# A Mamba layer and an expert-choice layer on one core: expert block by stages, last stage by groups of batches, and an earlier softplus copy

## The edit

Three parts, by stage.

**State loop and prologue.** ScalarE's softplus copy stands ahead of `evacuate(OUT)` in its step. `w_out` is centred over the 128 output channels on VectorE in the prologue (four instructions), which makes the mean of `O` over its channels zero.

```diff
+                if is_at(m, 0):
+                    pe.wait_ge(centred, 4)
...
+                        if not last:
+                            softplus(n + 1)
                         if not first:
                             evacuate(OUT, n - 1, 1 - par, no)
-                        if not last:
-                            softplus(n + 1)
...
+            nc.vector.tensor_reduce(w_mean[:], w_out[:], AX.X, ALU.add).then_inc(centred, 1)
+            dve.wait_ge(centred, 1)
+            nc.vector.tensor_scalar(w_mean[:], w_mean[:], 1.0 / DM, None, ALU.mult).then_inc(centred, 1)
+            dve.wait_ge(centred, 2)
+            for c in range(2):
+                nc.vector.tensor_scalar(w_out[:, c, :], w_out[:, c, :], w_mean[:, c:c + 1], None, ALU.subtract).then_inc(centred, 1)
```

```diff
+            XF = 4
+            LP = N // (CH * E)
...
-            xf = sb("xf", [P, 2, CH, DM], c=c)
-            hT = sb("hT", [P, GP, N], c=c)
+            xf = sb("xf", [P, XF, CH, DM], c=c)
...
-            tp, lp, yp = ps("tp3", [P, N], c), ps("lp3", [P, N], c), ps("yp3", [P, N], c)
+            tp, lp, yp = ps("tp3", [P, 2, N], c), ps("lp3", [P, N], c), ps("yp3", [P, N], c)
...
-            LAST = range(PAIRS - GP, PAIRS)
+            EARLY = (PAIRS - 1) // 3
+
+            def hT(n):
+
+                return xhT[:, 2 * n:2 * n + 2, 0:S]
...
+                def residual(g):
+                    pool.wait_ge(x_back[2 * g // G4], 16)
+                    for n in range(GP * g, GP * g + GP):
+                        pool.wait_ge(on_ready, n - GP + 1)
+                        gx = X[:, CH * n:CH * n + CH, :].rearrange("p (b c) d -> p b c d", c=2)
+                        nc.gpsimd.tensor_tensor(gx, gx, O[:, 2 * n:2 * n + 2], ALU.add).then_inc(x_ready, 1)
...
-                for half in range(2):
-                    pool.wait_ge(x_back[half], 16)
-                    with pool.Fori(half * PAIRS // 2, (half + 1) * PAIRS // 2) as n:
-                        pool.wait_ge(on_ready, CH * n + CH)
-                        gx = X[:, bass.ds(CH * n, CH), :].rearrange("p (b c) d -> p b c d", c=2)
-                        nc.gpsimd.tensor_tensor(gx, gx, O[:, bass.ds(2 * n, 2)], ALU.add).then_inc(x_ready, 1)
+                for g in range(1, G4):
+                    residual(g)
...
+                def scaled(n):
+                    act.wait_ge(ro_ready, n // GP + 1)
+                    for t in range(CH * n, CH * n + CH):
+                        o = O[:, t // 2, t % 2, :]
+                        ins = nc.scalar.activation(o, o, ACT.Copy, scale=rstdo[:, t:t + 1])
+                    ins.then_inc(on_ready, 1)
...
+                inverse_o(1)
+                for n in range(GP, 2 * GP):
+                    scaled(n)
+                for n in range(PAIRS):
+                    g = n // GP
+                    turned(n)
+                    if n % GP == 2 and g < G4 - 1:
+                        nc.scalar.preload_act_table_set(LOG_EXP)
+                        inverse_x(g + 1)
+                        if g < G4 - 2:
+                            inverse_o(g + 2)
+                    if g < G4 - 2 and n % GP > 1:
+                        first = GP * (g + 2) + 2 * (n % GP - 2)
+                        scaled(first)
+                        scaled(first + 1)
+                    if n % 3 == 2:
+                        for h in range(FH):
+                            gelu(n // 3, h)
+                    if n > 3 and n % 3 == 1:
+                        evacuate(n // 3 - 1)
+                evacuate(EARLY - 1)
+                for m in range(EARLY, PAIRS):
+                    gelu(m, 0)
+                    if m > EARLY:
+                        evacuate(m - 1)
+                    gelu(m, 1)
+                    if m == EARLY:
+                        act.wait_ge(soft, 2)
+                        nc.scalar.activation(L[:], L[:], ACT.Exp).then_inc(exp_done, 1)
+                evacuate(PAIRS - 1)
...
-                norm_o(0)
...
+                dve.wait_ge(ro_ready, 1)
+                dve.wait_ge(x_back[0], 16)
+                for t in range(GT):
+                    nc.vector.scalar_tensor_tensor(X[:, t, :], O[:, t // 2, t % 2, :], rstdo[:, t:t + 1], X[:, t, :],
+                                                   ALU.mult, ALU.add).then_inc(x0_ready, 1)
                 statistics_x(0)
...
-
-
-                norm(LAST[2], 0)
-                take_logits(LAST[0])
-                norm(LAST[3], 1)
-                for n in LAST[1:]:
-                    take_logits(n)
-                dve.wait_ge(lp_free, PAIRS)
+                norm(0)
+                norm(1)
+                statistics_o(1)
+                norm(2)
+                norm(3)
+                statistics_o(2)
+                for n in range(GP, PAIRS):
+                    g = n // GP
+                    if n % GP == 0:
+                        statistics_x(g)
+                    norm(n)
+                    if n % 3 == 1:
+                        products(n // 3 - 1)
+                    if n == LP + 1:
+                        take_logits(0)
+                    if n == GP + 1:
+                        statistics_o(3)
+                    if n == GP:
+                        dve.wait_ge(masks_ready, 2 + GB)
+                        nc.vector.tensor_copy(pick_b[:], mask_b[:].unsqueeze(2).broadcast_to([P, GB, P])).then_inc(copied, 1)
+                products(EARLY - 1)
+                take_logits(1)
...
+                products(EARLY)
...
-                    if r < GP - 1:
-                        products(LAST[r + 1])
+                rounds = CAP // 8
+                for r in range(rounds):
+                    products(EARLY + 1 + r)
                     for g in range(GROUPS):
...
+                products(EARLY + 1 + rounds)
...
+                for m in range(EARLY + 2 + rounds, PAIRS):
+                    products(m)
...
-                def body(g):
-                    for k in range(GP):
-                        n, par = GP * g + k, k % 2
-                        logits(n, k)
-                        gate_up(n, k)
-                        if k < 3:
-                            turn(n + 1, 1 - par)
-                        down(n)
-                        if k == 3:
-                            turn(n + 1, 1 - par)
...
-                turn(0, 0)
-                groups(pe, body)
-                logits(LAST[0], 0)
-                for k in range(1, GP):
-                    turn(LAST[k], k % 2)
-                    logits(LAST[k], k)
-                gate_up(LAST[0], 0)
-                down(LAST[0])
-                gate_up(LAST[1], 1)
...
+                turn(0)
+                for n in range(PAIRS):
+                    if n + 1 < PAIRS:
+                        turn(n + 1)
+                    logits(n)
+                    if n % 3 == 2:
+                        for h in range(FH):
+                            gate_up(n // 3, h)
+                    if n and n % 3 == 0:
+                        down(n // 3 - 1)
+                for m in range(EARLY, PAIRS):
+                    gate_up(m, 0)
+                    if m > EARLY:
+                        down(m - 1)
+                    gate_up(m, 1)
+                    if m == EARLY + 1:
+                        turn_scores()
+                    if m == PAIRS - 2:
+                        slots()
+                down(PAIRS - 1)
```

```diff
+    GT, CHUNKS = 2 * GB, GB // 2
+    AE = 2
+    ON_DVE, ON_POOL, ON_ACT = 0, 1, 2
...
+        def dve_tiles(g):
+
+            return 3 if g < G4 - 1 else 2
...
+        def tiles_of(g, chunk):
+
+            first = GT * g + 4 * chunk
+            return range(first, first + dve_tiles(g)), range(first + dve_tiles(g), first + 4)
...
+                pe.wait_ge(put_pool, n + 1)
...
+            nc.scalar.preload_act_table_set(LOG_EXP)
...
+            for n in range(B):
+                places(n)
+                g, i = (n - 11) // GB, (n - 11) % GB
+                if g >= 0:
+                    if i == 0:
+                        inverse(g)
+                    elif 1 <= i < 1 + CHUNKS:
+                        norm(g, i - 1)
+            inverse(G4 - 1)
+            for chunk in range(CHUNKS):
+                norm(G4 - 1, chunk)
...
+                nc.vector.tensor_scalar(put[:, n % 2, ON_DVE, :], row_t[:], slot_ib[:, ON_DVE, n:n + 1],
+                                        slot_wb[:, ON_DVE, n:n + 1], ALU.is_equal, ALU.mult).then_inc(put_dve, 1)
...
+            mine = [t for g in range(G4) for chunk in range(CHUNKS) for t in tiles_of(g, chunk)[0]]
+            places(0)
+            places(1)
+            for n in range(B):
+                finish(n)
+                g, i = (n - GB) // GB, n % GB
+                if g >= 0:
+                    if i == 0:
+                        variance(g)
+                    elif i >= 2:
+                        if i == 2:
+                            offset(g)
```

(34 more changed lines are left out.)

437 lines of the change are left out of this document (190 added, 247 removed).

## The computation

```python
# first layer: x + Mamba(LN(x)), inner width 256, 16 states a channel
u, x_gate = split(LN(x) @ in_proj_w);   u = silu(conv3(u) + conv_b)
delta, b, c = split(u @ x_proj_w);      delta = softplus(delta @ dt_proj_w + dt_proj_b)
h_t = exp(delta_t * a) * h_(t-1) + delta_t * b_t * u_t;   y_t = h_t . c_t
O = ((y + u * D_param) * silu(x_gate)) @ out_proj_w
x = x + LN(O)
# second layer: expert choice, 16 experts, width 256
t = LN(x)
scores = softmax(t @ gate_w.T)                     # over the experts
topk_w, topk_idx = top_k(scores.transpose, 32)     # each expert takes 32 tokens of each batch
out[token] += topk_w * expert(t[token])            # gelu(t Wg) * (t Wu) @ Wd, scattered back
out += shared(t)                                   # gelu(t Ws_g) * (t Ws_u) @ Ws_d, for all tokens
x = x + LN(out)
```

## Where the time went without the edit

| | us |
|---|---|
| median of 3 runs | 1434.86 |
| lowest and highest run | 1434.44, 1435.26 |
| the profiled execution | 1435.4 |
| span of its trace | 1433.7 |

### Profiler output for the unedited kernel

How to read it: one execution, slowest core, us unless ns; L and a number is a source line. 1 busy time by engine, 2 the same in 40 slices (tenths; PEclk the granted TensorE clock), 3 DMA queues, 4 the chain that set the end, 5 groups by cost and what they waited for, 6 DMA issues and landing times. The chain is left out here.

```text
span 1433.7 us, 16092 instructions
## 1 busy us (share of the span) xinstructions
PE 1091.7 (76%) x4121; PEld 506.5 (35%) x4128; DVE 1131.4 (79%) x1515; ACT 885.9 (62%) x1572; POOL 898.3 (63%) x463
## 2 busy tenths in 40 slices
PE   4667868867877877778778775368886889999791
PEld 2312222222222222222222221145564346666791
DVE  6589999999999999999999899876758952222486
ACT  3667667566667667667657665234442866666894
POOL 0299999999999999999999999521102730000003
PEclk9978898899889889999998987779977999999896
DMA  5644844843843853853753764200000001111004
GB/s 155 149 108 99 178 93 87 176 97 80 177 105 74 176 116 69 170 113 81 161 124 79 153 128 108 70 0 1 1 0 22 0 1 45 33 44 33 0 0 117
DMA packets 48434, 122.76 MB, mean 86 GB/s; under 512 B 5776, under 2 KB 20880, under 8 KB 42256
## 3 DMA queue, kind: packets, MB, share of 16 engines
q1 hardware_dynamic: 46816, 121.01, 37.9%
q10 hardware_dynamic: 1584, 1.36, 0.3%
HBM read 83.55 MB, written 5.24 MB: 62 GB/s over the span
## 5 line engine op out<-in xcount | busy, mean ns | idle before, releaser
L551 POOL TENSOR_TENSOR states<-b_dup,dup 128x1024 f32<-128x1024 f32 x256 | 596.4, 2356 | 65.5 <-DMA dup<-dd 62.3
L638 DVE TENSOR_TENSOR_SCAN da<-da,states 128x1024 f32<-128x1024 f32 x160 | 359.5, 2283 | 35.0 <-ACT da L393 26.3
L393 ACT ACTIVATE da<-dup,decay 128x510 f32<-128x510 f32 x512 | 327.4, 673 | 11.1 <-DVE states L638 11.1
L291 PE MATMUL yp<-states,fold 128*64 128x512 f32 x1024 | 277.6, 668 | 15.3 <-DVE states L570 9.1
L530 POOL TENSOR_TENSOR states<-states,X 128x1024 f32<-128x1024 f32 x96 | 226.0, 2354 | 30.8 <-DVE states L638 29.2
L638 DVE TENSOR_TENSOR_SCAN states<-da,states 128x1024 f32<-128x1024 f32 x96 | 218.7, 2278 | 8.2 <-ACT da L393 7.0
L570 DVE TENSOR_TENSOR states<-da,X 128x1024 f32<-128x1024 f32 x160 | 192.5, 1203 | 0.0
L1570 POOL TENSOR_TENSOR X<-X,xhT x4 | 12.0, 2993 | 250.4 <-DVE xhT L1550 250.4
L389 ACT ACTIVATE da<-zeros 128x4 f32<-128x4 f32 x177 | 31.0, 175 | 191.3 <-DVE states L570 190.7
L291 PEld LDWEIGHTS yp<-states,fold 128*64 128x64 f32 x1024 | 69.1, 151 | 211.5 <-issue 195.5
L1428 DVE TENSOR_TENSOR hx<-glx,upx 128x512 f32<-128x512 f32 x64 | 41.3, 684 | 126.6 <-ACT glx L1393 118.2
(11 more groups left out here) (184 smaller groups left out, 1781.2 us busy)
## 6 DMA issues: line engine op xcount, KB each, us to landing
b_dup<-bc_rows SPq DMA_DIRECT2D x32, 1024.0 KB, 9.6
dup<-dd SPq DMA_DIRECT2D x128, 256.0 KB, 11.0
X<-bc_rows SPq DMA_DIRECT2D x64, 512.0 KB, 10.3
out<-X SPq DMA_DIRECT2D x4, 1024.0 KB, 5.2
wg<-in_wgT SPq DMA_DIRECT2D x16, 128.0 KB, 2.1
wu<-in_wuT SPq DMA_DIRECT2D x16, 128.0 KB, 2.1
wd<-in_wdT SPq DMA_DIRECT2D x16, 128.0 KB, 2.3
bc_rows<-bcf SPq DMA_DIRECT2D x16, 64.0 KB, 1.6
```

What stands on the lines that cost most here:

```text
L291: last = nc.tensor.matmul(yp[64 * i:64 * i + 64, :], fold[:], states[:, (2 * step + i) % RING, s, :], start=False, stop=(q == 3 and s == S ...
L393: ins = nc.scalar.activation(factors[:, s, :].rearrange("p (b t) -> p b t", b=2)[:, :, 1:S], src[:, :, 1:S], ACT.Exp, scale=decay[:, col:c ...
L551: nc.gpsimd.tensor_tensor(states[:, i % RING], b_dup[:, par, s0:s0 + SPI, :], dup[:, par, 1, h, g, :].unsqueeze(1).broadcast_to([P, SPI, N ...
L638: nc.vector.tensor_tensor_scan(to.rearrange("p s t -> p (s t)"), factors.rearrange("p s t -> p (s t)"), ring.rearrange("p s t -> p (s t)") ...
```

## Expected

VectorE and GpSimd nearly fill the state loop, hand-overs bound the experts' first block, an uncovered tail ends the kernel. Savings of 9.5 + 15.5 + 6 = 31 us from 1435.4 give 1404.4, forecast as 1404, range 1389 to 1421.

## Measured

The edit saved 2.3% of the run time.

The changed kernel takes 1401.7 us (median; 1397.45 to 1406.63) where the kernel before takes 1434.7: a ratio of 0.9772, 95% interval 0.9753 to 0.9791. The forecast was 1404. The total is right; its three terms are not, and they offset each other: the loop gained more than its upper bound (11), the block less than its lower bound (8), the last stage almost twice its term.

A forecast was written before the change was run, and what follows sets the result against it.

The forecast's parts named there:

- its three terms: Whole kernel: state loop saves 9.5 us, experts' first block 15.5, last stage 6.
- the cap of 0.88: State loop: a pair gains its wait at L579, at most about 0.88 us, as next decays stand behind OUT's evacuation.
- The term for the short waits (7.7): State loop: the eleven pairs without waits of about 2.2 us gain their whole waits, 7.7 us together.
- the second rival: State loop doesn't shorten: the wait reappears at the next pair's first decays; 1413.5 us, chance 0.10.
- shift along unchanged: State loop: VectorE's wait at the next pair's start hangs on its gate after L579, so it moves along.
- the walk of the first phase: Experts' first block: following the engines' orders, VectorE has 46 us of work and some 30 of waits; scores at 1024.
- the charge of 6 for the clock: Experts' first block: 6 us charged for TensorE's lower granted clock after repeated waits of two or three us.
- The third rival: Experts' first block: clock stays at 1.2 GHz through the first phase, costing 24 us; 1422 us, chance 0.15.
- VectorE's 2.6 of a group: Last stage's loop: VectorE's cost above ScalarE's 2.2 us a group; last matmul 12 us later, bounds 6.6 and 18.
- tensor_scalar waits a whole instruction: Last stage: VectorE's normalization is held for a whole GpSimd instruction, 1.20 us instead of 0.26 for one tile.
- The fourth rival's point, 2.65: Last stage: GpSimd's placement decides the loop from 2.65 us, when 32 batches lose 34 us; 1440 at 2.7, chance 0.05.
- VectorE's waits for GpSimd, which were to stay under 20 us: Last stage: the forecast called itself wrong if these waits exceed 20 us.

The follow-up runs named there:

- swap: The kernel before with only the softplus copy moved ahead of OUT's evacuation: 1423.28 us, ratio 0.9912.
- experts: The kernel before with only the new experts' first block and the centring of w_out: 1425.88 us, ratio 0.9942.
- fill: The changed kernel with matmuls of ident by ident added where TensorE waited in the block's first phase: 1395.07 us, ratio 0.9716 to before.
- best: The changed kernel with those added matmuls, more ahead of the logits of pairs 3, 7 and 8, and the last loop's additions on VectorE: 1394.68 us.
- scatter: The kernel before with only the new last stage: 1421.1 us, ratio 0.9908.
- place2: The changed kernel with the last stage's second placement back on VectorE, GpSimd only adding: 1404.02 us, ratio 0.9771 to before.
- whole: The changed kernel itself, run again beside its parts: 1402.25 us, ratio 0.9775 to before.
- adds_dve: The changed kernel with the last stage's loop additions moved from GpSimd to VectorE: 1401.41 us, ratio 0.9758 to before.
- final: The changed kernel with added ident matmuls, ScalarE's scalings of groups 2 and 3 one pair later, last loop's additions on VectorE: 1384.43 us, ratio 0.9660 to before.

## Review

### Why the prediction came out as it did

**Loop: forecast 9.5, measured 12.25 (12.3 in `swap`).** The mechanism held, and so did the cap of 0.88 for one kind of pair: those with slow softplus matmuls waited 2.2 at L579, and now the scan behind it waits 1.3 for decays behind OUT's evacuation. But they are not the same pairs, and five instead of three. The term for the short waits (7.7) was too large: of 0.53 to 0.83 a pair, 0.33 comes back at the next scan, by another step than the one weighed (the buffer that L574 frees, not OUT's evacuation). Listed pair by pair for pairs 1 to 14 the new waits are 9.4 us of the 14.2, which is the second rival in part. What made up for it was not in the sum: the waits at the pairs' starts fell from 24.6 to 19.9, where the forecast had them shift along unchanged. Together these make 9.5 of the 12.25; some 1.2 more are short waits and the first pair, and 1.5 lie in no wait of VectorE's. Why the waits at the starts fell stays open; in `swap` the granted clock is no higher around the short ones (0.90 to 0.94 beside most waits of 0.99 to 1.17, 1.00 beside those of 2.0 to 2.5).

**Prologue: right.** The centring takes 1.05 us off a wait of 1.66 and costs nothing.

**Block: forecast 15.5, measured 6.7 (9.4 in `experts`).** The step that failed is the walk of the first phase. Its head is right: the first norm begins 13.6 us after the block's start (13.3 forecast), the first logits 25.5 (26.7); a scalar_tensor_tensor takes 0.27 (0.24). From the scores to the slot indices it took 28.25 (29). But the scores came at 113.8, where the walk had 102 and the charge of 6 for the clock, which the forecast put on top, makes 108. That charge was about right: the matmuls of `fill` give back 7.0 us (3.9 against `experts`). What the walk missed is ScalarE's order: the scalings stand ahead of the Gelus and of the next turned tiles, and moving them gives another 5.0 on top of `fill`, where the forecast had nothing. VectorE shows it too: it waits 6.4 us for each of the five early products (31.8 in all), where 5 was walked. So some 5.7 of the 8.8 missed lie ahead of the scores. The other 3 lie behind: the gather starts 60.7 after the scores (59 forecast), and gather and experts take 239.2 instead of 237.9, where 0.5 less was forecast; that is within what they vary by from kernel to kernel. The third rival, TensorE at 1.2 GHz through the phase, didn't come: it said 24 us; the clock was 0.74 on average, and the matmuls of `fill` gave back 4 to 7.

The Trainium skill (TensorE: Matmul & The Clock Gate, What's actually happening) says that the throttled state is the default and activity releases it. The trace agrees: the same stretch has 0.74, 0.92 and 1.00 in the changed kernel, `fill` and `best`, and what differs is work put into waits.

**Last stage: forecast 6, measured 11.5 (11.8 in `scatter`).** The loop grew by 7.75 where 12 was taken, near the lower bound of 6.6: the forecast added VectorE's 2.6 of a group to ScalarE's 2.2, and by the periods of the batches the two whole groups added 2.5 and 3.1. The tail is 11.9 instead of 13.5, with the 256 KB store at 2.4 (2.5 taken). The placement on GpSimd was mis-sized, 1.22 instead of 0.5, near its upper bound; it cost and gained nothing (`place2`), because the step "tensor_scalar waits a whole instruction", read off an addition in the earlier trace rows, doesn't hold for GpSimd's placement. The fourth rival's point, 2.65, is far from 1.22. VectorE's waits for GpSimd, which were to stay under 20 us, are some 11: about 0.8 for each of ten norms and 1 for each of three instructions of the variance.

So the total was met because the last stage and the loop gave 8.2 more than forecast (5.5 and 2.75), the block 8.8 less. The range was as wide as the terms' errors need; that the single number came within 2.3 us was luck.

### What to carry to other kernels

Cutting a stage into smaller passes that start behind waits is paid twice on TensorE: price the first pass behind a wait at 1.2 GHz, as the one shown behind 3.41 us ran, or put short work of no use into the wait. Walk every engine's order for such a stage, the one that is far from full too: what stands ahead of the instruction that the others wait for is on the path. When a wait is taken away, list everything that the next instruction needs, buffers too, since the next latest thing comes back at once. GpSimd beside VectorE is not one price: ask for each kind of instruction whether it stops the other, and test an offload together with what already stands in that queue.

### What the runs showed of the hardware that was not expected

GpSimd's tensor_scalar (one tensor and two columns of scalars read) doesn't stop VectorE, its tensor_tensor stops some of VectorE's instructions. In `whole`, 10 norms that start during a GpSimd addition take 1.12 us on average, 14 that start during a GpSimd placement 0.33, and 18 with GpSimd idle 0.34. VectorE's statistics and its addition out of PSUM aren't stopped even by an addition: three statistics that start during one take 0.29 on average (0.27 to 0.28 otherwise), two additions out of PSUM 0.42 (0.41 to 0.43).

The other way round a placement does give way. In `adds_dve`, and again in `final`, GpSimd's placements take 1.22 us, but the four that run beside an addition of VectorE's, and not only at its very end, take 1.63 to 1.78. Two of them, one behind the other, and the additions:

```profile
1358.09 3.42 POOL L1645 TENSOR_SCALAR put<-row_t,slot_i,slot_w 128x256 f32<-128x256 f32 x2 [0.57 <-PE yss L1517]
1358.09 0.69 DVE L1611 TENSOR_TENSOR X<-X,xhT 128x512 f32<-128x512 f32 x1
...
1359.74 0.68 DVE L1611 TENSOR_TENSOR X<-X,xhT 128x512 f32<-128x512 f32 x1
```

The Trainium skill (SBUF — State Buffer, Who interferes with whom) calls the shared port pair an exclusive lock for whole instructions; GpSimd's additions agree with that (a norm that starts 0.1 us into one ends 0.1 after it), its placements run beside VectorE's norms as if there were none.
